# A graph network of attention, experts and two convolutions on one core: the first and third convolution pass with the features as weights and the edge counts as the moving operand

**Trace summary.** The page is one execution under the profiler, slowest core; times in us unless marked ns, Lnnn a source line. Parts: engine busy times, 40 slices in busy tenths (PEclk is TensorE's granted clock), DMA queues, the critical chain, the costliest instruction groups (busy, mean ns, idle before and its releaser), DMA issues. The chain is left out here.

```text
span 1813.6 us, 35470 instructions
## 1 busy us (share of the span) xinstructions
PE 1610.7 (89%) x11902; PEld 1392.5 (77%) x11902; DVE 1069.2 (59%) x1828; ACT 1100.9 (61%) x2030; POOL 81.0 (4%) x116
## 2 busy tenths in 40 slices
PE   5777677699999999998999899999999999995496
PEld 4666666599999999995666799987777888774464
DVE  4598889589999999995554222232322123668611
ACT  1377777788888888884344566656565655654121
POOL 3000000000000000002000100000000000111312
PEclk9888889799999999999999999999999999997698
DMA  7315565265040303003000344345554444566200
GB/s 187 103 61 164 156 173 153 74 157 117 16 101 15 101 15 89 14 1 86 1 0 1 96 118 115 102 112 138 138 136 109 119 103 121 144 163 152 65 15 22
DMA packets 134298, 170.00 MB, mean 94 GB/s; under 512 B 17105, under 2 KB 125830, under 8 KB 134179
## 3 DMA queue, kind: packets, MB, share of 16 engines
q1 hardware_dynamic: 124268, 155.61, 32.7%
q0 software_dynamic: 6368, 9.36, 2.0%
q10 hardware_dynamic: 3542, 3.46, 0.9%
HBM read 114.58 MB, written 53.76 MB: 93 GB/s over the span
## 5 line engine op out<-in xcount | busy, mean ns | idle before, releaser
L1597 PE MATMUL ps_sets<-arena,kinds_mem 125*125 125x195 bf16 x2500 | 448.3, 247 | 24.5 <-DVE kinds_mem L1361 15.9
L1345 ACT ACTIVATE kinds_mem<-ed_rows,es_mask 125x625 bf16<-125x625 f32 x500 | 367.3, 810 | 59.2 <-PE ps_sets L1603 30.7
L1603 PE MATMUL ps_sets<-arena,kinds_mem 125*125 125x195 bf16 x2300 | 397.9, 249 | 0.0
L1597 PEld LDWEIGHTS ps_sets<-arena,kinds_mem 125*125 125x125 bf16 x2500 | 343.8, 138 | 31.3 <-DVE kinds_mem L1361 23.2
L2559 ACT ACTIVATE onewide<-ring 125x625 fp32r (+1 forms) x350 | 239.7, 721 | 182.3 <-PE oneps L2293 179.1
L1603 PEld LDWEIGHTS ps_sets<-arena,kinds_mem 125*125 125x125 bf16 x2300 | 309.3, 134 | 0.0
L2293 PE MATMUL oneps<-oneparts_b,onewide 125*125 125x512 f32 x1125 | 263.8, 396 | 0.0
L2293 PEld LDWEIGHTS oneps<-oneparts_b,onewide 125*125 125x125 f32 x1125 | 208.3, 186 | 53.5 <-DVE onefull L2415 2.1
L1353 DVE TENSOR_TENSOR kinds_mem<-kinds_mem,blk 125x2500 bf16<-125x2500 bf16 x120 | 182.4, 1520 | 36.1 <-ACT kinds_mem L1345 30.7
L723 DVE TENSOR_TENSOR X<-iota_mem,cut_mem 128x2500 bf16<-128x2500 bf16 x125 | 178.1, 1459 | 14.8 <-issue 14.5
L1361 DVE TENSOR_TENSOR kinds_mem<-blk,kinds_mem 125x2500 bf16<-125x2500 bf16 (+1 forms) x110 | 167.5, 1523 | 8.2
(11 more groups left out here) (395 smaller groups left out, 2069.5 us busy)
## 6 DMA issues: line engine op xcount, KB each, us to landing
ring<-counts SPq DMA_DIRECT2D x50, 683.6 KB
ring<-countsT SPq DMA_DIRECT2D x45, 683.6 KB
countsT<-kinds_mem SPq DMA_DIRECT2D x25, 683.6 KB
blk<-counts SPq DMA_DIRECT2D x20, 546.9 KB
counts<-blk SPq DMA_DIRECT2D x3, 3418.0 KB
counts<-kinds_mem SPq DMA_DIRECT2D x2, 3418.0 KB
ed_rows<-ed_dram SPq DMA_DIRECT2D x16, 273.4 KB
ring<-counts SPq DMA_DIRECT2D x50, 79.3 KB
```

Of the source, the lines that this page charges most:

```text
L1345: return k.nc.scalar.activation(kinds_of(k)[:, slot, 0, :], k.ed_b[:, h, :], ACT.Relu, scale=MASK_SCALE, bias=k.es_mask[:, t, h:h + 1])
L1597: t_.matmul(out[0], kind[0], z[0], start=(t == 0), stop=False)
L1603: last = t_.matmul(out[1], kind[1], z[1], start=False, stop=(t == T - 1))
```

**Starting point.**

- time, median of 3 runs: 1813.56 us (1812.8 to 1814.14)
- the profiled execution's own time: 1815.34 us
- its span in the profile: 1813.6 us
- TensorE busy (matmul): 1610.7 us, 89%
- TensorE weight loads: 1392.5 us, 77%
- VectorE busy: 1069.2 us, 59%
- ScalarE busy: 1100.9 us, 61%
- mean granted TensorE clock: 0.951

**Reference program.**

```python
def _hconv(x, W, b, src, dst, n):
    xt = x @ W
    ones = jnp.ones(src.shape, xt.dtype)
    D = jax.ops.segment_sum(ones, src, num_segments=n)
    B = jax.ops.segment_sum(ones, dst, num_segments=n)
    Dinv = jnp.where(D > 0, 1.0 / D, 0.0)
    Binv = jnp.where(B > 0, 1.0 / B, 0.0)
    m = jax.ops.segment_sum(xt[src], dst, num_segments=n) * Binv[:, None]
    out = jax.ops.segment_sum(m[dst], src, num_segments=n) * Dinv[:, None]
    return out + b
...
h = _prelu(_hconv(x, W1, b1, src, dst, n), a)
h = _hconv(h, W2, b2, src, dst, n) + x
return _prelu(h, a)
```

**Patch.** In passes 0 and 2 the operands are swapped. The weights are now the features (125 rows x 128 columns, four such pieces per row tile: two halves of the columns, a low and a high part of each) and the moving operand is the wide tile of counts, cut in 376 and 250 columns because a bank holds 512. Low and high part go to the same bank, so there are four banks, and they hold the block's sums already transposed: VectorE copies them to `meansT`, the transposes and ScalarE's copies are gone, and the multiplication by W follows after the first five tiles of the next block. The division by the degree moves behind the multiplication by W. The degrees no longer come from a column of ones in pass 0: in the attention, head 0 gets a 196th column of ones, and VectorE copies the two columns of counts of each piece to `dst_sums`. Passes 1 and 3 are as before.

```diff
+WP = W3 + 1          # W3 = 195
 ...
 (attention, VectorE, per piece)
                         dve.wait_ge(slope_done, U * q + ORDER.index(u) + 1)
+                        if h == 0:
+                            v.tensor_copy(k.dst_sums[:, bass.ds(U * data(b) + u, 1), :].rearrange("p a e -> p (a e)"),
+                                          ps[0:P, BANK[0][u], 0:2 * WP].rearrange("p (e c) -> p e c", e=2)[:, :, W3:WP].rearrange("p e a -> p (e a)"))
                         v.scalar_tensor_tensor(out=both[:, u, :], in0=ps[0:P, BANK[h % 2][u], 0:W3],
 ...
 (attention, TensorE)
-                                        z = [parts[:, t, h, e, :, :].rearrange("p c d -> p (c d)") for e in range(2)]
-                                        out = [ps[0:P, BANK[h % 2][u], e * W3:(e + 1) * W3] for e in range(2)]
+                                        width = WP if h == 0 else W3
+                                        z = [parts[:, t, h, e, 0:width] for e in range(2)]
+                                        out = [ps[0:P, BANK[h % 2][u], e * WP:e * WP + width] for e in range(2)]
 ...
 (convolutions)
+    COLS = ((0, 3 * P + 1), (3 * P, QB))
+    TAKE = ((0, 3 * P), (3 * P, QB))
 ...
+                def sums_across(n, i, after):
+                    rows = ROWS[n]
+                    q = U * n + i
+                    for s in range(NS):
+                        pe.wait_ge(hi_done, U * n + s % U + 1)
+                        pe.wait_ge(lo_done, U * n + s % U + 1)
+                        turns = [(0,), (1,)] if s in (0, NS - 1) else [(0, 1)]
+                        for some in turns:
+                            for w in range(U):
+                                t = s * U + w
+                                if some[0] == 0:
+                                    pe.wait_ge(wide_done, TB * q + t + 1 + RB * U)
+                                for c in some:
+                                    c0, c1 = COLS[c]
+                                    for f in range(KF):
+                                        bank = KF * c + f
+                                        if t == 0:
+                                            pe.wait_ge(c_out, U * q + bank + 1)
+                                        for part in range(2):
+                                            last = t_.matmul(ps[:, bank, 0:c1 - c0],
+                                                             rows[:, t % T, part * F + f * 128:part * F + (f + 1) * 128], wide[:, t % RF, c0:c1],
+                                                             start=(t == 0 and part == 0), stop=(t == TB - 1 and part == 1))
+                                        if t == TB - 1 and bank < 3:
+                                            last.then_inc(sum_done, 2 if bank == 2 else 1)
+                                if some[-1] == 1:
+                                    last.then_inc(wide_used, 1)
+                        if s in after:
+                            after[s]()
 ...
-                                    if n == 0:
-                                        t_.matmul(ps[0:P, kk, 0:FD], tile, rows[:, t % T, F:X2], start=(t == 0), stop=False)
-                                        last = t_.matmul(ps[0:P, kk, 0:F], tile, rows[:, t % T, 0:F], start=False, stop=(t == TB - 1))
-                                    else:
-                                        last = t_.matmul(ps[0:P, kk, :], tile, rows[:, t % T, 0:2 * F], start=(t == 0), stop=(t == TB - 1))
+                                    last = t_.matmul(ps[0:P, kk, :], tile, rows[:, t % T, 0:2 * F], start=(t == 0), stop=(t == TB - 1))
 ...
-                def transposes(c, i):
-                    for b, tiles in enumerate(BANKS):
 ...
-                                last = t_.transpose(ps_w[:, b, (s * KF + q) * P:(s * KF + q + 1) * P],
-                                                    tmp[:, u, q * 128:(q + 1) * 128], k.ident[0:P, 0:P])
 ...
-                    sums(2 * c, 0, {})
+                    sums_across(2 * c, 0, {})
                     pe.wait_ge(w_in, 32)
                     with pe.Fori(1, U) as i:
-                        sums(2 * c, i, {0: lambda: transposes(c, i - 1), 1: lambda: products(c, i - 1)})
-                    sums(2 * c + 1, 0, {0: lambda: transposes(c, U - 1), 1: lambda: products(c, U - 1)})
+                        sums_across(2 * c, i, {0: lambda: products(c, i - 1)})
+                    sums(2 * c + 1, 0, {0: lambda: products(c, U - 1)})
 ...
+                def sums_out(n, i):
+                    q = U * n + i
+                    for c, (c0, c1) in enumerate(TAKE):
+                        for f in range(KF):
+                            bank = KF * c + f
+                            if bank < 3:
+                                dve.wait_ge(sum_done, (U - 1) * q + (bank + 1 if bank < 2 else 4))
+                            else:
+                                dve.wait_ge(wide_used, TB * (q + 1) + RF)
+                            v.tensor_copy(meansT[:, f, c0:c1], ps[:, bank, 0:c1 - c0]).then_inc(c_out, 2 if bank == 3 else 1)
+                        v.drain().then_inc(h_ready, 1)
 ...
 (products_out)
-                        m = len(tiles)
-                        v.tensor_copy(full[:, tiles[0]:tiles[0] + m, :].rearrange("p u f -> p (u f)"), ps_w[0:P, b, 0:m * F])
+                        for s, u in enumerate(tiles):
+                            v.tensor_scalar(full[:, u, :], ps_w[0:P, b, s * F:(s + 1) * F], inv[:, 0, bass.ds(i * U + u, 1)], None, ALU.mult)
```

More of the change, by code:

```diff
@@ L38 @@
 HI_MASK = -4096
-FD = F + 2
-X2 = FD + F
+X2 = 2 * F
 D1 = DH + 1
 W3 = 3 * D1
-ARENA = T * HEADS * 2 * W3
+WP = W3 + 1
+ARENA = T * HEADS * 2 * WP
 HIDDEN = 1024
@@ L632, in zparts, with zrows @@
 def zparts(k):
-    return k.arena[:, :].rearrange("p (t h e c d) -> p t h e c d", t=T, h=HEADS, e=2, c=3)
+    return zrows(k)[:, :, :, :, 0:W3].rearrange("p t h e (c d) -> p t h e c d", c=3)
+def zrows(k):
+    return k.arena[:, :].rearrange("p (t h e s) -> p t h e s", t=T, h=HEADS, e=2)
 def count_phase(k):
@@ L730, in _ @@
                 third(T - 1)
+                v.memset(zrows(k)[:, :, 0, :, W3:WP].rearrange("p t e a -> p t (e a)"), 1.0)
                 dve.wait_ge(blk_done, U * T + U)
@@ L1027, in _, with transpose_counts_phase @@
                         last.then_inc(hist_done, 1)
-def transpose_counts_phase(k, name, counts, countsT, with_max):
+def transpose_counts_phase(k, name, counts, countsT, with_max, plane):
     nc = k.nc
@@ L1078, in _ @@
                     v.drain()
+                    v.tensor_reduce(out=k.dst_sums[:, bass.ds(i, 1), plane:plane + 1].rearrange("p a c -> p (a c)"), in_=tr[:, :], axis=AXX, op=ALU.add)
+                    v.drain()
                     if with_max:
@@ L1110, in gat_attend_phase @@
     with scope(nc) as (sb, pb, sem):
-        ec = sb(name + "edge_max", [P, T, HEADS], FP32)
+        ec = k.es_mask
         has = sb(name + "has_edge", [P, T, HEADS], FP32)
@@ L1404, in gat_separable_phase @@
         mv = sb("set_bn_mv", [P, U, 2], FP32)
-        minus = k.iota_mem[0:P, 0:WN * HEADS * W3].rearrange("p (w h c) -> p w h c", w=WN, h=HEADS)
+        minus = k.iota_mem[0:P, 0:WN * HEADS * WP].rearrange("p (w h c) -> p w h c", w=WN, h=HEADS)
         ps = pb("ps_sets", [128, 8, 512], FP32)
@@ L1471, in scaled @@
                         act.sem_inc(act_passed, 1)
-                        a.activation(slope[:, u, :], ps[0:P, BANK[h % 2][u], W3:2 * W3], ACT.Copy,
+                        a.activation(slope[:, u, :], ps[0:P, BANK[h % 2][u], WP:WP + W3], ACT.Copy,
                                      scale=k.dst_exp[:, bass.ds(U * data(b) + u, 1), h, 1:2].rearrange("p a e -> p (a e)")).then_inc(slope_done, 1)
@@ L1566, in block_kinds @@
                                 make_kinds(b, h, m)
-                v.tensor_scalar(minus[:, :, :, :], zparts(k)[:, W0:W0 + WN, :, 1, :, :].rearrange("p t h c d -> p t h (c d)"), -1.0, None, ALU.mult)
+                v.tensor_scalar(minus[:, :, :, 0:W3], zrows(k)[:, W0:W0 + WN, :, 1, 0:W3], -1.0, None, ALU.mult)
+                v.memset(minus[:, :, 0, W3:WP], -1.0)
                 v.drain()
@@ L1580, in _ @@
             def _(pe):
-                parts = zparts(k)
+                parts = zrows(k)
                 for j in range(U):
@@ L1598, in _ @@
                                         if m == WHOLE and h in WHOLE_HEADS:
-                                            t_.matmul(out[1], kind[0], minus[:, s, h, :], start=False, stop=False)
+                                            t_.matmul(out[1], kind[0], minus[:, s, h, 0:width], start=False, stop=False)
                                             last = t_.matmul(out[1], cnt[:, t, u * P:(u + 1) * P], z[1], start=False, stop=False)
@@ L1765, in _ @@
                 v.drain().then_inc(cleared, 1)
-                v.memset(k.pa[:, :, 2 * F:X2].bitcast(FP32), 1.0)
                 v.memset(g5_parts[:, :, :, 0, :], 1.0)
@@ L2165, in convolutions_phase @@
```

(48 more changed lines are left out.)

**Outcome.** Run time went down by 1.0%.

The changed kernel takes 1796.28 us (median of 4 runs, 1794.27 to 1796.7); the kernel before took 1813.85 us beside it (1812.8 to 1817.05). The ratio is 0.9898, with a 95% interval of 0.9881 to 0.9915: 17.6 us less by the medians.

A forecast was written before the change was run, and what follows sets the result against it. TensorE's matmul stream was taken to set the time in all four passes. Operand swap -7, transposes -10.5 and attention +2.5 sum to -15 us, so 1798.5 us, in a range of 1788 to 1811.

The forecast's parts named there:

- TensorE sets the time in the passes: All four passes: TensorE busy for the whole of each stretch, ScalarE only about 60%, so the matmul stream counts.
- The transposes give about 10 us: Passes 0 to 2: removing them saves 0.98 us a block, 10 to 11 us for ten blocks, 10.5 in the sum.
- The swap of the operands gives 7 us more: Passes 0 and 2: a tile costs 1.16 us against 1.20 and 1.175, saving 5 and 2 us over 125 tiles.
- a straight line by the column: Matmuls in passes 0 and 2: about 0.453 ns a column, from 0.235 us at 512 columns and 0.120 at about 257.
- Next to nothing for each instruction, although the weights change every time: Matmuls in passes 0 and 2: hardly any fixed cost beside about 0.453 ns a column, even with new weights.
- The attention gives 2.5 us back: Attention: 25 small copies on VectorE and one more column in a quarter of the matmuls add 1 to 4 us.
- The way to the other side: Passes 0 and 2: 1000 250-column FP32R matmuls cost 0.3 us more each, ending near 2100 us; chance of slower 0.15.

**Why the prediction was right, and where it was not.**

The change swaps the operands of the first and third convolution pass (the features become the weights, the counts are streamed), which removes 100 transposes, and moves the degrees into the attention. The time went from 1813.85 to 1796.28 us (ratio 0.9898, 0.9881 to 0.9915). The main cause is the transposes: they lay in the stream of an engine that is busy from end to end, and cost about 10 us. 1798.5 us had been forecast, in a range of 1788 to 1811.

**TensorE sets the time in the passes: right.** It was busy for all of 172.4 us of pass 0 before and for all of 163.8 us after. So its stream can be priced piece by piece, and in the traces the four passes became 16.8 us shorter, where the whole time fell by 17.6 us.

**The transposes give about 10 us: right.** They had been priced at 0.98 us a block, for ten blocks, from their start to that of the next sum. That is 9.8 us, and the sum was made with 10.5. With the ten transposes a block put back and the multiplication by W moved five tiles later, the kernel took 1807.98 us, 11.7 us more by the medians; its ten runs lie in two groups, 9.3 and 13.5 us above the changed kernel, for a reason that is not known. By the trace, of the lower group, the passes took 10.4 us more. That is over 9.8, because the first sum after the transposes runs some 0.08 us long too. ScalarE's copies of the transposed sums stayed out of that run, and a block's transposes took 1.00 us without them as 0.98 with them: the copies were not on the path.

**The swap of the operands gives 7 us more: right in size.** A tile had been priced at 1.16 us, against 1.20 in pass 0 and 1.175 in pass 2, on a straight line by the column through two measured matmuls: 0.173 us for 376 columns and 0.117 for 250. The trace after has 0.171 to 0.173 and 0.115 to 0.116. With the transposes put back the kernel was still 6 us faster than the one before (ratio 0.9966, 0.9955 to 0.9977): pass 0 took 167.7 us for 172.6, and pass 2 165.6 for 167.9, which is 4.9 and 2.3 us where 5 and 2 had been forecast. The 1.20 came from taking 22 us off pass 0 for transposes and products, but the source of that figure, the 168.0 us of pass 2 less 147, gives 21. With 21 the tile is 1.21 us and the term 8; this slip and that of the 10.5 nearly cancel in the sum. Most of this is fewer columns in a tile, 2504 for 2570 and 2560, at the 0.449 ns that a run with 126 more columns in 1000 matmuls measured (56.6 us): 0.030 and 0.025 us a tile, or 3.7 and 3.1 us a pass. The remainder in pass 0, about 1 us, fits two matmuls fewer a tile, and the shortfall of 0.8 us in pass 2 three more; that was not measured by itself.

**"Next to nothing for each instruction, although the weights change every time": wrong as a rule.** It held because no matmul of these passes had fewer than 250 columns. With every matmul of the two passes split in two over the same columns, the starts of those with 188, 126 and 124 columns lay alike 0.110 to 0.112 us apart at full clock, and the kernel took 2003.46 us. The line would have given 0.086 and 0.057 us and no loss. So the second piece of the change, 250 columns at 0.116 us, sits 0.004 us above a floor. What holds the floor, the load of 128 four-byte columns or something else in the pair, was not isolated. The Trainium skill, "TensorE: Matmul & The Clock Gate", section "LDWEIGHTS (loading the stationary operand)", gives a load's time as its columns over 1.2, in ns; for 128 columns that would be an estimated 107 ns, and the 112 ns of the run with split matmuls are near it. But the same rule gives an estimated 104 ns for the attention's 125-column BF16 loads, and there the loads with their matmuls of 195 columns start 84 to 86 ns apart (medians after and before), so the agreement does not show that the load holds the floor.

**The attention gives 2.5 us back: wrong, and the step that made the forecast 2 us too high.** Without it the forecast would have been 17.5 us less time, and 17.6 were measured. The argument was that VectorE is 92% busy there and TensorE waits for it at times, so 25 more copies, of the two columns of counts, must show. They took 0.149 us each, 3.7 us of VectorE's time, but the stretch went from 468.9 to 468.4 us, and TensorE's waits for VectorE in it from 15.9 to 16.6 us; and a kernel without the copies and the extra column took 469.8 us there, with 17.8 us of such waits, and 1798.93 us in all. VectorE had 53 us without work in that stretch before (468.9 less 416.2 busy) and still has 51 (468.4 less 417.9), so there was room for the copies.

**The way to the other side, a matmul in FP32R (the 4-byte type of the passes' sums) of fewer than 256 columns that runs in several passes like plain FP32: did not occur.** It was priced at 0.3 us more for each 250-column matmul and about 2100 us. They take 0.116 us. In plain FP32 the multiplication by W needs two matmuls of 0.216 us for one product of 256 columns.

The start of pass 0 came 3.2 us earlier in the trace after (1010.8 for 1014.0 us), 1.7 us of it ahead of any changed stage. The five traces that have the change start pass 0 at 1009.7 to 1012.7 us, so the stages ahead of it spread by 3 us among themselves, and one trace of the kernel before shows no effect there.

**What to carry to other kernels.**

Where one engine is busy from end to end, take the distance of two starts, not the duration of one, as the price of an instruction: from two widths one gets the line, and here a line through 257 and 512 columns gave the price of 376 and of 250 to 2%. Do not follow it below the narrowest width that the trace has: there the price of a matmul with a new weight load stopped falling at 0.112 us, and twice as many half-width matmuls cost 207 us. And small work added to an engine that is 92% busy cost nothing here, as its idle stretches had room for it; look at what the idle time is, before a few per cent are charged to the path.

**What was not expected of the hardware.**

- FP32R matmuls cost 0.45 ns a column at a granted clock of 1.00, and 0.232 us for 512 columns. The plain FP32 matmuls of 256 columns start 0.216 us apart, two of them for one product. The Trainium skill, "TensorE: Matmul & The Clock Gate", section "Back-to-back issue gap", has N/2.4 + 2.5 ns for N columns as the isolated distance of two matmuls, which is an estimated 216 ns for 512 columns, and about 131 ns for 512 columns in a stream of loads and matmuls. Here it is 232 ns for FP32R with a load for each, above both, and the measurement decides.
- With the split matmuls pass 0 began at a granted clock of 0.50 and stayed there for 100 us, with TensorE at 50.00 of 50.00 us busy, before it rose to 1.00; pass 2, with the same stream, ran at 1.00 throughout. That cost this run some 49 us. The fall itself is in every trace, before the change too (0.51 in the first 3.5 us of pass 0): TensorE stands idle for 7 to 8 us ahead of pass 0, and nowhere ahead of pass 2. What differs is the way back. In the changed kernel (the first two lines) the clock is back at 1.00 within some 5 us of the pass's start, and with the split matmuls (the last line) it is not. Why the same idle time led to 5 us at the lower level in one kernel and to over 100 us in the other stays open.

```profile
1010.80:1015.00 4.20, 4.19 (x13) 4.20 (x14) 3.86 (x8) 0.83 (x3) 1.11 (x1) 0.50 0.66 161
1015.00:1020.00 5.00, 5.00 (x36) 5.00 (x36) 2.62 (x19) 2.72 (x7) 1.31 (x5) 0.92 0.19 47
1020.00:1050.00 30.00, 30.00 (x142) 30.00 (x142) 0.00 (x0) 10.14 (x23) 0.00 (x0) 0.50 0.19 48
```
